# Expert bias and mask as fp32r products of 64 rows side by side in the array, with x in two loads and a new order of work

### What is the reference?

```python
# x (32, 256, 128), adj (256, 256); everything float32
xn = layernorm(x)
h = relu(einsum('ts,bsh->bth', adj, xn @ Wg0 + bg0))
h = relu(einsum('ts,bsh->bth', adj, h @ Wg1 + bg1))
for p in (1, 2, 3, 4):                 # windows of p tokens, one LSTM each
    last = lstm_last(Wih[p-1], Whh[p-1], bih[p-1], bhh[p-1], windows(h, p))
    h[:, p-1::p] = last                # the last token of each window
x = x + h
xf = layernorm(x).reshape(-1, 128)
idx = argmax(xf @ router_w.T + router_b, axis=-1)      # one of 32 experts
t = relu(einsum('nd,ndh->nh', xf, W1[idx]) + b1[idx])  # W1 (32, 128, 32)
x = x + relu(einsum('nh,nhd->nd', t, W2[idx]) + b2[idx])
```

### Which lines change?

The product with bias and mask becomes fp32r and has 64 rows (32 of mask with the bias's high part in the picked expert, 32 of its low part). Two of them, for two different tiles, lie in rows 0 to 63 and 64 to 127 of the array, one behind the other in the program, and write to different banks. So one Eb now serves two banks (j and j+1), every first layer is a unit Ew of its own ahead of it, and the tiles are numbered anew (tile_of). The bias is split into two fp32r parts by three operations on VectorE, where six bf16 steps on VectorE and three copies on ScalarE had made three parts. The mask is made on GpSimd after the first of these. x comes in two loads of 256 KB in place of four of 128 KB, the adjacency load moves to ScalarE's queue, and the row of graph biases is loaded once and spread over the partitions by a product with ones and a copy, in place of a load that repeats it 128 times. All four engines have a new order; the tables of ScalarE and VectorE are left out here.

```diff
@@ -157,24 +156,24 @@
 
 ORDER = {
     "PE":
-        "warm9 t2 wc t0 t1 u2 t3 u1 u0 u3 y1 y0 y2 z0 z1 y3 a1 a0 z2 X10 a2 z3 X00 a3 X20 X30 X40 X50 Et0 X41 H41  "
-        "Ex0 X51 El0 H51 Eo0 fill4 Ew00 Ew01 Eb00 Eb01 X60 Et1 Eb02 X61 H61 Eb03 Ex1 X62 El1 H62 Eq00 Eo1 Eq01 Eq02  "
-        "Eb10 Eb11 X63 Et2 X64 Eq03 H64 Ex2 Eb12 X65 El2 H65 Eb13 Eo2 Eq10 X66 H66 Eb20 Eq11 Eq12 Eb21 Et3 Eq13 Eb22  "
-        "Eq20 Ex3 Eb23 Eq21 El3 Ew31 Eq22 Ew30 Eo3 Eq23 Eb30 Eb31 Eb32 Eb33 Eq30 Eq31 Eq32 Eq33",
+        "warm9 t1 gb wc t0 t2 u1 t3 u0 u2 y1 y0 z1 u3 y2 z0 y3 a1 a0 X10 z2 X00 z3 a2 a3 X20 X30 X40 X50 Et0 X41 H41  "
+        "Ex0 X51 El0 H51 fill4 Ew00 Ew01 Eo0 Eb00 X60 Et1 Ew02 X61 H61 Ew03 Ex1 Eb02 X62 El1 H62 Eq00 Eq01 Eq02 Ew10  "
+        "Eq03 Eo1 Ew11 X63 Et2 X64 Eb10 H64 Ew12 Ex2 X65 El2 H65 Eq10 Ew13 X66 Eb12 H66 Eo2 Ew20 Ew21 Eb20 Eq11 Eq12  "
+        "Et3 Eq13 Ew22 Ew23 Eb22 Ex3 Eq20 Eq21 El3 Eq22 Eq23 Ew30 Eo3 Ew31 Eb30 Ew32 Ew33 Eb32 Eq30 Eq31 Eq32 Eq33",
...
     "Pool":
-        "const0 lp0 lp1 lp2 lp3 mask lw0a lw0b gbias const1 ew0a ew0b lw1a lw1b lw2a e10 e11 e20 e12 e21 e13 ew1a  "
-        "lw2b p0 hb0 hb1 e22 hb2 hb3 e23 e30 e31 lw3a ew1b lw3b p1 ew2a ew2b ew3a lw4a e4 ew3b lw4b p2 p3",
+        "const0 lp1 lp0 lp2 lp3 lw0a const1 lw0b gbias ew0a ew0b ew1a ew1b ew2a mask e10 e11 e20 hb0 e12 e13 lw1a  "
+        "hb1 p0 lw1b hb2 e21 hb3 e22 e23 e30 e31 lw2a ew2b lw2b p1 ew3a ew3b lw3a lw3b e4 lw4a lw4b p2 p3",
 }
...
@@ -225,10 +225,8 @@
         router = sb("router", [P, 2, E], F32R)
         ew_raw = sb("ew_raw", [P, 2 * E * HE + E])
         gbias = sb("gbias", [P, 4 * MP])
-        eb_rest = sb("eb_rest", [3 * E, 2, HE + P + E])
-        eb_part = sb("eb_part", [3 * E, 3, HE + P + E], BF16)
-        eb_cat = sb("eb_cat", [3 * E, HE + P + 2 * E], BF16)
-        b1_sel = sb("b1_sel", [4 * E, E, HE], BF16)
+        eb_cat = sb("eb_cat", [4 * E, HE + P + 2 * E], F32R)
+        b1_sel = sb("b1_sel", [4 * E, E // QP, HE], F32R)
 
         st1 = sb("st1", [P, TILES, 6])
         mv1 = sb("mv1", [P, TILES, 2])
...
@@ -262,7 +260,7 @@
         logits, cand = sb("logits", [P, TILES, E]), sb("cand", [P, TILES, E])
         lmax, best = sb("lmax", [P, TILES]), sb("best", [P, TILES])
         oh4 = sb("oh4", [P, BTILES, 4 * E], BF16)
-        ohT = sb("ohT", [4 * E, TOK], BF16)
+        ohT = sb("ohT", [4 * E, TOK], F32R)
 
         NHM = 4
         hm_hi, hm_lo = ([t[:, n, :] for n in range(NHM)] for t in hi_lo("hm", [P, NHM, QP * BLOCK]))
...
@@ -342,6 +340,10 @@
 
             return range(k * BTILES, k * BTILES + BTILES)
 
+        def tile_of(j, n):
+
+            return j % QP * (EQ // QP) + j // QP * QP + n
+
         def mid_bank(k, j):
 
             return bank[j] if k == NBLOCK - 1 else mid_ps[j % 2]
@@ -366,18 +368,17 @@
         @block.sync
         def _(sp):
             x_v = x_nat_d.rearrange("s (j d) -> s j d", d=P)
-            bg_v = gnn_w_d[0:1, 2 * P:4 * P].rearrange("s (r h) -> s r h", r=2)
-            for b in range(2):
-                sp.dma_start(x_nat[:, KT * b:KT * b + KT, :], x_v[:, KT * b:KT * b + KT, :]).then_inc(x_loaded[b], 16)
-            sp.dma_start(adj[:, :], adjT_d).then_inc(adj_loaded, 16)
-            sp.dma_start(gb[:, :, :], bg_v.to_broadcast([P, 2, P])).then_inc(gb_loaded, 16)
+            for u in range(GB // PAIR):
+                js = slice(PAIR * KT * u, PAIR * KT * u + PAIR * KT)
+                sp.dma_start(x_nat[:, js, :], x_v[:, js, :]).then_inc(x_loaded[u], 16)
             load_weight(sp, "ih1").then_inc(lw_loaded[0], 16)
             sp.dma_start(lb_raw[:, :, :], lstm_b_d.rearrange("h (a g) -> h a g", a=2)).then_inc(lb_loaded, 16)
             load_weight(sp, "ih2").then_inc(lw_loaded[1], 16)
             load_weight(sp, "hh2").then_inc(lw_loaded[1], 16)
             sp.dma_start(xT[:, :], xT_d).then_inc(xT_loaded, 16)
             sp.dma_start(ew_raw[:, :], expert_w_d).then_inc(ew_loaded, 16)
-            sp.dma_start(eb_raw[:, :], expert_b_d).then_inc(eb_loaded, 16)
+            sp.dma_start(eb_raw[0:3 * E, :], expert_b_d).then_inc(eb_loaded, 16)
+            sp.dma_start(eb_raw[3 * E:4 * E, :], expert_b_d[0:E, :]).then_inc(eb_loaded, 16)
             for p in (3, 4):
                 load_weight(sp, f"ih{p}").then_inc(lw_loaded[p - 1], 16)
                 load_weight(sp, f"hh{p}").then_inc(lw_loaded[p - 1], 16)
...
@@ -439,10 +441,14 @@
 
             def mask_experts():
 
-                pool.wait_ge(zeros_made, 1)
-                nc.gpsimd.affine_select(out=b1_sel[:, :, :], in_=zeros[:, 0:HE].unsqueeze(1).to_broadcast([4 * E, E, HE]),
-                                        compare_op=ALU.is_equal, fill=UNPICKED, base=-3 * E,
-                                        pattern=[[-1, E], [0, HE]], channel_multiplier=1).then_inc(mask_made, 1)
+                pool.wait_ge(eb_step, 1)
+                for g in range(QP):
+                    rows = slice(2 * E * g, 2 * E * g + E)
+                    nc.gpsimd.affine_select(out=b1_sel[rows, :, :], in_=eb_cat[rows, 0:HE].unsqueeze(1).to_broadcast([E, E // QP, HE]),
+                                            compare_op=ALU.is_equal, fill=UNPICKED, base=-g * (E // QP),
+                                            pattern=[[-1, E // QP], [0, HE]], channel_multiplier=1)\
+                        .then_inc(mask_made, 1)
+                    pool.wait_ge(mask_made, g + 1)
 
             def add_x(k, at, n, h, view=lambda v: v):
 
@@ -532,6 +538,12 @@
                 for _ in range(n):
                     nc.tensor.matmul(bank[6][:, :], zeros[:, 0:P], zeros[:, :], start=True, stop=True)
 
+            def spread_bias():
+
+                pe.wait_ge(ones_made, 1)
+                pe.wait_ge(gb_loaded, 16)
+                nc.tensor.matmul(gb_ps[:, 0:2 * P], ones_row[:, :], gb_row[:, :], start=True, stop=True).then_inc(gb_ready, 1)
+
             def centred_weight():
 
                 pe.wait_ge(centre_made, 2)
...
@@ -677,6 +691,16 @@
                 elif i >= 2:
                     pe.wait_ge(hm_lo_ready, i - 1)
 
+            def first_layer(k, j):
+
+                pe.wait_ge(ew_lo_made, (tile_of(j, QP - 1) * P + P - 1) // (2 * P) + 1)
+                pe.wait_ge(xn2T_lo_ready, k + 1)
+                mid_is_free(k, k * EQ // QP + j)
+                for n in range(QP):
+                    w = slice(W1_AT + tile_of(j, n) * P, W1_AT + tile_of(j, n) * P + P)
+                    three(mid_bank(k, j)[:, n * BLOCK:n * BLOCK + BLOCK], ew_hi[:, w], ew_lo[:, w], xn2T_hi[:, cols(k)],
+                          xn2T_lo[:, cols(k)], n == 0, False, shared=True)
+
             def expert(kind, k, j=None):
                 i = None if j is None else k * EQ // QP + j
                 if kind == "t":
@@ -695,11 +719,11 @@
                 elif kind == "l":
 
                     pe.wait_ge(const_made, N_CONST)
-                    pe.wait_ge(eb_cat_made, 3)
+                    pe.wait_ge(eb_cat_made, QP)
                     pe.wait_ge(ew_lo_made, 1)
                     pe.wait_ge(xn2T_lo_ready, k + 1)
                     o = misc_ps[:, 0:BTILES * 2 * E].rearrange("p (n e) -> p n e", e=2 * E)
-                    nc.tensor.matmul(o, ones16[:, :], eb_cat[:, RB_AT:RB_AT + 2 * E].unsqueeze(1).to_broadcast([3 * E, BTILES, 2 * E]),
+                    nc.tensor.matmul(o, ones_r[:, :], eb_cat[0:2 * E, RB_AT:RB_AT + 2 * E].unsqueeze(1).to_broadcast([2 * E, BTILES, 2 * E]),
                                      start=True, stop=False)
                     for n in range(BTILES):
                         t = slice(k * BLOCK + n * P, k * BLOCK + n * P + P)
@@ -714,42 +738,30 @@
                         mm = nc.tensor.transpose(o16[0:4 * E, n * P:n * P + P], oh4[:, n, :], ident16[:, :])
                     mm.then_inc(ohT_ps_ready, 1)
                 elif kind == "w":
-
-                    pe.wait_ge(ew_lo_made, (j * QP * P + QP * P - 1) // (2 * P) + 1)
-                    pe.wait_ge(xn2T_lo_ready, k + 1)
-                    mid_is_free(k, i)
+                    first_layer(k, j)
+                elif kind == "b":
+                    pe.wait_ge(mask_made, QP)
+                    pe.wait_ge(b1_made, QP)
+                    pe.wait_ge(ohT_ready, k + 1)
                     for n in range(QP):
-                        w = slice(W1_AT + (j * QP + n) * P, W1_AT + (j * QP + n) * P + P)
-                        three(mid_bank(k, j)[:, n * BLOCK:n * BLOCK + BLOCK], ew_hi[:, w], ew_lo[:, w], xn2T_hi[:, cols(k)],
-                              xn2T_lo[:, cols(k)], n == 0, False, shared=True)
-                elif kind == "b":
-
-                    pe.wait_ge(b1_made, 1)
-                    pe.wait_ge(ohT_ready, k + 1)
-                    ahead = (k, j) in W1_AHEAD
-                    if not ahead:
-                        pe.wait_ge(ew_lo_made, (j * QP * P + QP * P - 1) // (2 * P) + 1)
-                        mid_is_free(k, i)
-                    for n in range(QP):
```

(109 more changed lines are left out.)

### What does the profiler show before the change?

The page is one execution under the profiler, slowest core; times in us unless marked ns, Lnnn a source line. Parts: engine busy times, 40 slices in busy tenths (PEclk is TensorE's granted clock), DMA queues, the critical chain, the costliest instruction groups (busy, mean ns, idle before and its releaser), DMA issues.

```text
span 91.7 us, 1759 instructions; the slowest of 8 cores (89.7 to 91.7 us)
## 1 busy us (share of the span) xinstructions
PE 84.5 (92%) x577; PEld 75.0 (82%) x577; DVE 61.5 (67%) x171; ACT 51.5 (56%) x124; POOL 32.5 (35%) x76
## 2 busy tenths in 40 slices
PE   4959999999959999879999999999999999999980
PEld 1319988999938878569999998999999988999970
DVE  0326353278775799987928999598897879582820
ACT  0506631599999995867559183628167660605600
POOL 7035992076747935067773003740000003000000
PEclk9999999999999999999999999999999999999999
DMA  1789998910000000000000000000010001000101
GB/s 17 209 221 228 380 337 268 266 64 7 0 4 4 4 0 0 0 0 0 7 0 0 0 0 0 7 0 0 0 36 21 0 4 63 1 0 0 57 0 57
DMA packets 3144, 5.19 MB, mean 57 GB/s; under 512 B 480, under 2 KB 1856, under 8 KB 3008
## 3 DMA queue, kind: packets, MB, share of 16 engines
q1 hardware_dynamic: 2704, 4.70, 17.5%
q10 hardware_dynamic: 432, 0.39, 1.2%
HBM read 4.56 MB, written 0.52 MB: 55 GB/s over the span
## 4 chain that ended last, share of the span: by engine, by line
PE 70%; DVE 13%; DMA 6%; issue 3%; ACT 3%; POOLq 1%; ACTq 0%; POOL 0%; DVEq 0%
PE bank L525 12%; PE bank L526 11%; PE bank L527 11%; DMA x_nat<-in_x_nat 6%; PE bank L560 4%; PE bank L569 4%; PE bank L620 4%; PE bank L659 3%; PE bank L660 3%; PE bank L737 3%; PE bank L555 3%; PE bank L664 3%; ACT gact L849 2%; PE bank L550 2%; PE bank L564 2%
## 5 line engine op out<-in xcount | busy, mean ns | idle before, releaser
L849 ACT ACTIVATE gact<-bank,gbias 128x256 f32<-128x256 f32 (+1 forms) x52 | 21.7, 491 | 11.1 <-PE bank L664 8.5
L896 DVE SCALAR_TENSOR_TENSOR hm_lo<-bank,hm_hi 128x512 fp32r<-128x512 f32 x16 | 10.6, 686 | 1.1 <-ACT hm_hi L869 1.0
L525 PE MATMUL bank<-xn2T_hi,ew_hi 128*128 128x256 f32 x32 | 11.3, 352 | 0.0
L869 ACT ACTIVATE hm_hi<-bank 128x512 fp32r<-128x512 f32 x16 | 9.2, 593 | 3.5 <-PE bank L527 1.8
L421 POOL TENSOR_TENSOR ve<-mv,eps 128x2 f32<-128x2 f32 x8 | 2.0, 245 | 22.3 <-DVE mv L905 22.3
L449 POOL TENSOR_TENSOR x2T<-h_of_p,xT 128x64 f32<-128x64 f32 (+6 forms) x18 | 5.7, 342 | 11.4 <-DVE h_of_p L996 11.4
L525 PE MATMUL bank<-hm_hi,ew_hi 128*128 128x256 f32 x32 | 9.5, 298 | 0.0
L526 PE MATMUL bank<-xn2T_hi,ew_lo 128*128 128x256 f32 x32 | 9.0, 280 | 0.0
L527 PE MATMUL bank<-xn2T_lo,ew_hi 128*128 128x256 f32 x32 | 9.0, 280 | 0.0
L526 PE MATMUL bank<-hm_hi,ew_lo 128*128 128x256 f32 x32 | 9.0, 280 | 0.0
L527 PE MATMUL bank<-hm_lo,ew_hi 128*128 128x256 f32 x32 | 8.9, 279 | 0.0
(11 more groups left out here) (123 smaller groups left out, 232.4 us busy)
## 6 DMA issues: line engine op xcount, KB each, us to landing
lw_raw<-in_lstm_w SPq DMA_DIRECT2D x5, 256.0 KB, 9.5
ew_raw<-in_expert_w SPq DMA_DIRECT2D x1, 1040.0 KB, 11.3
lw_whole<-in_lstm_w SPq DMA_DIRECT2D x2, 256.0 KB, 7.0
xT<-in_xT SPq DMA_DIRECT2D x1, 512.0 KB, 8.1
out_x<-x_nat SPq DMA_DIRECT2D x4, 128.0 KB, 1.8
x_nat<-in_x_nat SPq DMA_DIRECT2D x2, 128.0 KB, 3.8
x_nat<-in_x_nat ACTq DMA_DIRECT2D x2, 128.0 KB, 5.4
adj<-in_adjT SPq DMA_DIRECT2D x1, 256.0 KB, 5.5
```

The costliest lines, as they stand in the source:

```text
L525: nc.tensor.matmul(o, w_hi, r_hi, start=start, stop=False, skip_group_check=shared)
L849: nc.scalar.activation(gact[:, BUFFER[k], q, 0:N], gate_ps(k, i, q), ACT.Tanh if q == G_ else ACT.Sigmoid, bias=gbias[:, b:b + 1]).then_in ...
L869: nc.scalar.activation(hm_hi[i % NHM][:, :], mid_bank(k, j)[:, :], ACT.Relu).then_inc(hm_hi_ready, 1)
L896: return nc.vector.scalar_tensor_tensor(out=dst, in0=src, scalar=0.0, in1=hi.bitcast(F32), op0=ALU.max, op1=ALU.subtract)
```

### How fast was the old version?

| | before |
|---|---|
| median of 3 runs | 93.65 us (93.56 to 94.35) |
| profiled execution | 93.8 us, span 91.7 us on its slowest core |
| spans of the eight cores | 89.7 to 91.7 us |
| granted TensorE clock | 1.000 on seven cores, 0.997 on core 0 |
| PE busy | 84.5 us (92%), 577 matmuls |
| weight loads (PEld) busy | 75.0 us (82%) |
| DVE, ACT, POOL busy | 61.5, 51.5, 32.5 us |
| share of the chain that ended last | PE 70%, DVE 13%, DMA 6%, issue 3%, ACT 3% |

### What did the forecast say?

The prediction took TensorE to bound the kernel where the change acts. Its terms, 1.9 - 0.4 - 0.2 + 0.6 - 0.3 + 0.2, summed to 1.8 us less, for 91.9 us, with a range from 90.5 to 93.5 us.

### Faster or slower?

New time over old: 1.043, so slower.

The changed kernel takes 97.82 us (median of 4 runs, 97.39 to 98.04) where the kernel before takes 93.61 us (93.37 to 94.35): a ratio of 1.043, with a 95% interval of 1.036 to 1.050. It is 4.2 us slower, where 1.8 us less had been forecast.

What follows compares the result with a forecast made beforehand.

Steps and rivals of the forecast that it cites:

- TensorE bounds the kernel; what leaves its queue leaves the time: From 45 to 75 us TensorE is busy 29.9 of 30 us, so what leaves its queue should leave the time almost whole.
- 16 pairs cost 1.9 us in place of 3.8: Bias and mask products: 32 at about 0.12 us cost 3.8 us; as 16 side-by-side pairs 1.9 us, so 1.9 us goes.
- The 0.4 us taken off for weight loads: Bias and mask products: the 32 still load weights one by one, with loads nearly as busy as matmuls; saving reduced 0.4 us.
- The coarser grain costs 0.2 us: Mid banks: both are filled before either can be drained, put at a cost of 0.2 us.
- The head gains 0.6 for x and loses 0.3 for the bias row: Head: x first on its own queue shrinks TensorE's wait some 0.6 us; the bias row's product and copy cost 0.3 us.
- The lighter split gives 0.2 us: Bias split: fewer operations on ScalarE and VectorE, which gives perhaps 0.2 us.
- The rival: Pairs: halves do not overlap, nothing saved; grain 0.2, bias product 0.3, mid-bank stalls 0.5 us: 94.65 us; slower's chance 0.09.
- the chance of 0.09 for slower: Whole kernel: the chance given to a time slower by over 1%, beside 0.74 for faster and 0.17 for within 1%.

### Why was the prediction wrong?

**The main cause.** Where TensorE goes from products of 128 rows to one of 64 and back, it stands still for a moment, and the change put such products in 16 places: 8 groups of two pairs, 4 second-layer biases and 4 router biases (one of the second-layer biases stands right behind a group). Of these 7, 4 and 3 lie in the late stretch, from the first product of the last LSTM stream to VectorE's last operation, where TensorE is the limit. With the same products in the same order, all made 128 rows, the time fell from 97.82 to 95.09 us (from 1.043 to 1.015 of the kernel before), and the late stretch (median of eight cores in one profile) from 51.20 to 49.00 us, where it was 48.23 before the change. With nothing but eight bias products of the old kernel cut from 96 rows to 64, that kernel went from 93.95 to 95.42 us. The Trainium skill names the mechanism in "TensorEngine Tiling (Array Packing)", section "Key Properties": "Changing tiling mode (not just tile) drains the TensorE". The trace agrees so far as no weight load reaches over such a border: among full products a load starts 0.11 us ahead of its product, at both borders it starts together with it (87.78 and 88.22 us). It gives the price too: a visit adds about 0.2 to 0.4 us to what its products would cost without the stop.

**TensorE bounds the kernel; what leaves its queue leaves the time.** The premise was right, and it worked against the change: what came into that queue, stops of 0.2 to 0.4 us, came into the time too.

**16 pairs cost 1.9 us in place of 3.8.** This is the main step that failed, though half of it is right. Two products of 64 rows do run side by side: their two loads start together, and those of the next pair 0.11 us later. What failed is the price of a pair by the pitch of its neighbours, as if a switch were free. A group of four costs 0.62 us against 0.48 for four full products, so 8 groups would add 1.1 us instead of saving 1.9. Measured alone (pairs kept, the single products at 128 rows) the pairs lengthened the late stretch by 0.59 us, from 49.00 to 49.59. The 0.4 us taken off for weight loads was charged to the wrong thing: what cost time was not that each load takes its turn, but its late start at the border.

**What the prediction did not see at all.** The change also cut the second-layer bias and the router bias from 96 rows to 64, as a by-product of having two parts instead of three. These have no partner to run beside, so they pay the switch and get nothing: with them at 128 rows and the pairs kept, the late stretch was 49.59 us in place of 51.20, so they cost 1.61 us, more than the pairs themselves. The profile before had the evidence that 96 rows cost nothing extra (the router's bias started 0.12 us after its neighbour and the next product 0.04 us after it), and no row of it had a 64-row product at all. A first use of a shape deserved a price of its own, and I gave it none but the neighbours' pitch.

**The coarser grain costs 0.2 us.** With all rows at 128 the late stretch is still 0.8 us longer than before the change. One wait of 0.47 us for the low part of an LSTM state makes up about half of that: the one core without this wait had 48.57 us, against 49.00 in the median and 48.23 before. How the rest is shared between the grain and the new order is open.

**The head gains 0.6 for x and loses 0.3 for the bias row.** The first term was good (the wait went from 1.14 to 0.57 us on the slowest cores), the second was too small: the product of one row takes 1.15 us of TensorE there, and from the end of that wait to the first adjacency product it is 5.43 us in place of 4.93. The start of the adjacency products is level in these two profiles, 11.40 and 11.34 us on the slowest cores. But it varies from run to run: its median over the cores was 8.66 to 10.78 us in the five profiles of kernels with the new head and 9.76 and 10.18 us in the two with the old one, so the net of 0.3 us is neither shown nor ruled out.

**The lighter split gives 0.2 us.** It cost instead. VectorE has three operations of the split where it had five (not six), but two of them stand ahead of the first LSTM results and run beside the new mask, 1.69 us together. With them moved behind six other units, the stretch from the first adjacency product to the last LSTM stream fell from 31.13 to 30.35 us, so they had cost 0.8 us. That stretch was 29.41 us before the change, and about 0.9 us of the difference stays unexplained by a run.

**The rival.** The way to slower that was named was that the halves do not overlap, at 94.65 us. They do overlap, and the time lies another 3 us above it. No rival held a cost at the border of the group. So the chance of 0.09 for slower went to a mechanism that did not occur.

The sum as measured: from the last LSTM stream to the end 1.61 (unpaired products) + 0.59 (pairs) + 0.77 (rest) = 2.97 us, from the first adjacency product to that stream 1.72 us, the head about 0. Together 4.7 us by medians of the profiles, and 4.2 us in the times.

### What carries over to other kernels?

A product of 64 rows is only cheap among its like: in a stream of 128-row products each visit to it cost 0.2 to 0.4 us, as much as two or three full products of 256 columns. Pack small products side by side only where many stand in a row. As an estimate from the rows above: a group of two pairs saves two pitches, 0.24 us, and pays 0.62 - 0.24 = 0.38 us for the borders, so more than three pairs in a row would be needed to gain; no run here tried it. Look also for products that become small by the way; full rows were the cheaper form here. The runs filled them with values that change the result, and filling them with zeros, which would keep it, was not run. When TensorE is near 100% busy, price a change from the distances between starts on both sides of the new instruction, since the busy share does not show such stops.

### What did the runs show of the hardware beside this?

The same instructions ran at two speeds in the head, by core and by run, in the kernel before too. In one profile of the changed kernel the four 128x128 float32 matmuls of a batch took 0.61 us on core 1 (at 7.02 us) and 1.06 us on core 4 (at 9.09 us), and the spread of the bias row 0.69 us and 1.22 us. The first line is of core 1, the second of core 4:

```profile
7.02 0.61 PE L569 MATMUL bank<-wc,x_t 128*128 128x128 f32 x4
```

```profile
9.09 1.06 PE L569 MATMUL bank<-wc,x_t 128*128 128x128 f32 x4
```

The granted clock reads 1.00 in both stretches, so these rows do not say why. On core 7 of the same profile it fell to 0.50, the lower of the two levels (1.2 GHz), in the head, after TensorE had waited 1.13 us for x until 6.00 us. There the four matmuls (at 7.81 us) took 1.22 us, so the slow pace is near that of the lower clock though the rows of core 4 do not show one. The window of core 7:

```profile
8.00:9.00 1.00, 1.00 (x5) 1.00 (x6) 0.00 (x0) 1.00 (x4) 0.69 (x1) 0.50 1.06 260
```

The pace goes with the start of the adjacency products, between about 8 and 11 us (9.3 to 11.4 in the kernel before), and through the slowest core it can move a whole time by more than the 0.6 us that the pairs cost.

And 96 rows behave as 128 here, 64 do not. In bf16 a router bias of 96 rows starts 0.12 us after its neighbour and the next product 0.04 us after it, as around a full product with the mask (0.13 and 0.04 us); with 64 rows it is 0.20 and 0.16 us. No run has a row count between 64 and 96.
